# Router queries of a decoder layer: four batches at once in split halves, with the cross rows written by ScalarE

## The edit

The router's queries are computed for four batches at once, as three products of halves for each half of the depth; the router's weight is split for it, its high half by ScalarE and its low half by GpSimd. VectorE no longer writes the normalized cross rows: it computes a shift for each row (minus mean times reciprocal deviation), and ScalarE writes the rows with that shift and scale. GpSimd takes one low half of a weight for each batch, so that the fourth piece and those behind it come one batch later; the low halves of the last two pieces go from VectorE to GpSimd, and ScalarE takes their high halves after it has copied the router's scores.

```diff
-        rstd3 = sb("rstd3", [P, 1])
+        rstd3 = sb("rstd3", [P, 2])
+        shift3 = sb("shift3", [P, 2])
...
+        wqr_hi = at("wqr_hi", "pT", 1024, [P, KC, P], f32r)
+        wqr_lo = at("wqr_lo", "pT", 1024 + KC * P, [P, KC, P], f32r)
...
             def cross_rstd(b):
                 pool.wait_ge(s["var3_ready"], b + 1)
-                nc.gpsimd.tensor_tensor(rstd3[:, :], var3[:, :], power[:, 0:1], ALU.pow).then_inc(s["rstd3_ready"], 1)
+                nc.gpsimd.tensor_tensor(rstd3[:, b % 2:b % 2 + 1], var3[:, :], power[:, 0:1], ALU.pow
+                                        ).then_inc(s["rstd3_ready"], 1)
 
             cross_rstd(0)
             wide_low(0)
             pair_terms(2, 0)
             wide_low(1)
             pair_terms(2, 1)
+            low(wqr_lo[:, :, :], wqr_sb[:, :, :], wqr_hi[:, :, :], (s["wqr_hi_ready"], 1), "wqr_lo_ready")
             cross_rstd(1)
             attn_rstd(B - 1)
             pair_terms(3, 0)
             x2_low(0)
             pair_terms(3, 1)
             wide_low(2)
-            wide_low(3)
-            for b in range(2, B):
+            for b in range(2, B - 1):
                 cross_rstd(b)
                 if b + 2 < B:
                     pair_terms(b + 2, 0)
-                if b < B - 1:
-                    x2_low(b - 1)
+                x2_low(b - 1)
                 if b + 2 < B:
                     pair_terms(b + 2, 1)
-                if b < B - 1:
-                    wide_low(b + 2)
-            for b in (B - 2, B - 1):
-                wide_low(b + 3)
-                x2_low(b)
-            wide_low(NP - 1)
+                wide_low(b + 1)
+            cross_rstd(B - 1)
+            x2_low(B - 2)
+            wide_low(B)
+            x2_low(B - 1)
+            for i in range(B + 1, NP):
+                wide_low(i)
             fl = "p c e -> p (c e)"
             low(deT_lo[:, :, :].rearrange(fl), deT[:, :, :].rearrange(fl), deT_hi[:, :, :].rearrange(fl),
                 (s["deT_hi_ready"], 1), "deT_lo_ready")
+            for i in range(NP, NW):
+                w, hi, lo = wide[i]
+                low(lo, w, hi, (s["weights_hi_ready"], i + 1), "ue_lo_ready")
...
-                    act.wait_ge(s["route_query_in_psum"], b - 1)
...
+            def cross_out(b):
+                act.wait_ge(s["shift3_ready"], b + 1)
+                nc.scalar.activation(x2[:, b, :], res2[:, b % 2, :], ACT.Identity, bias=shift3[:, b % 2:b % 2 + 1],
+                                     scale=rstd3[:, b % 2:b % 2 + 1]).then_inc(s["x2_ready"], 1)
+
+            def route_cols(g):
+                act.wait_ge(s["route_query_in_psum"], g + 1)
+                if g == 0:
                     act.wait_ge(s["route_queries_zeroed"], 2)
 
-                cols = qm[:, 2 * P * b:2 * P * (b + 1)].rearrange("p (t e) -> p t e", e=2)
+                cols = qm[:, 2 * TG * P * g:2 * TG * P * (g + 1)].rearrange("p (t e) -> p t e", e=2)
                 for e in range(2):
-                    nc.scalar.copy(cols[64 * e:64 * e + 64, :, e], ps[64 * e:64 * e + 64, 7, 0:P]
+                    nc.scalar.copy(cols[64 * e:64 * e + 64, :, e], ps[64 * e:64 * e + 64, 7, :]
                                    ).then_inc(s["route_queries_ready"], 1)
...
             wide_high(0)
             wide_high(1)
+            act.wait_ge(s["loaded_wqr"], 16)
+            nc.scalar.copy(wqr_hi[:, :, :], wqr_sb[:, :, :]).then_inc(s["wqr_hi_ready"], 1)
             act.wait_ge(s["avT_in_psum"], B)
             nc.scalar.copy(avT[:, :, :], avT_ps).then_inc(s["avT_ready"], 1)
             cross_query_rows(3)
+            cross_out(0)
             x2_cols(0)
+            cross_out(1)
             wide_high(2)
-            wide_high(3)
-            act.wait_ge(s["loaded_de"], 16)
-            nc.scalar.copy(deT_hi[:, :, :], deT[:, :, :]).then_inc(s["deT_hi_ready"], 1)
             for b in range(2, B):
                 if b + 2 < B:
                     cross_query_rows(b + 2)
-                for i in wide_at(b):
-                    wide_high(i)
+                if b == 2:
+                    act.wait_ge(s["loaded_de"], 16)
+                    nc.scalar.copy(deT_hi[:, :, :], deT[:, :, :]).then_inc(s["deT_hi_ready"], 1)
+                else:
+                    cross_out(b - 1)
+                wide_high(b + 1)
                 x2_cols(b - 1)
-                route_cols(b - 2)
+                if b == B - 2:
+                    route_cols(0)
+            cross_out(B - 1)
+            wide_high(B + 1)
 
             def gate_silu(u):
                 act.wait_ge(s["gate_up_in_psum"], u + 1)
...
                 g, m = divmod(u, FM)
                 nc.scalar.copy(hT_hi[:, m, 512 * g:512 * (g + 1)], gs[:, u % 3, :]).then_inc(s["hidden_hi_ready"], 1)
 
+            x2_cols(B - 1)
             gate_silu(0)
-            x2_cols(B - 1)
-            route_cols(B - 2)
-            route_cols(B - 1)
+            wide_high(B + 2)
+            route_cols(1)
             gate_silu(1)
             hidden_high(0)
-            for i in range(NP, NW):
-                wide_high(i)
+            wide_high(B + 3)
             routing_scores(0)
             routing_scores(1)
             act.wait_ge(s["toep_ready"], H)
...
             act.wait_ge(s["x_bias_ready"], B)
             for k in range(TK):
                 nc.scalar.mul(rank_w[:, k, :], ident_bf[:, :], float(TK - k)).then_inc(s["rank_weights_ready"], 1)
+            for i in range(NP, NW):
+                wide_high(i)
 
...
-            def cross_out(b):
+            def cross_shift(b):
                 dve.wait_ge(s["rstd3_ready"], b + 1)
-                V.tensor_scalar(x2[:, b, :], res2[:, b % 2, :], mv3[:, 0:1], rstd3[:, :], ALU.subtract, ALU.mult
-                                ).then_inc(s["x2_ready"], 1)
+                V.tensor_scalar(shift3[:, b % 2:b % 2 + 1], mv3[:, 0:1], rstd3[:, b % 2:b % 2 + 1], -1.0, ALU.mult,
+                                ALU.mult).then_inc(s["shift3_ready"], 1)
...
             attn_norm(B - 1)
-            cross_out(0)
+            cross_shift(0)
             cross_products(2, 1)
             cross_res(1)
             attn_res(B - 1)
             cross_products(3, 0)
-            cross_out(1)
+            cross_shift(1)
             attn_out(B - 1)
             cross_products(3, 1)
             for b in range(2, B):
                 cross_res(b)
                 if b + 2 < B:
                     cross_products(b + 2, 0)
-                cross_out(b)
+                cross_shift(b)
                 if b + 2 < B:
                     cross_products(b + 2, 1)
 
...
             dve.wait_ge(s["consts_ready"], 3)
             hidden(0)
             hidden(1)
-            for i in range(NP, NW):
-                w, hi, lo = wide[i]
-                dve.wait_ge(s["weights_hi_ready"], i + 1)
-                V.tensor_tensor(lo, w, hi, ALU.subtract).then_inc(s["ue_lo_ready"], 1)
...
-            def route_query(b):
-                pe.wait_ge(s["x2T_ready"], 2 * b + 1)
-                if b >= 1:
-                    pe.wait_ge(s["route_queries_ready"], 2 * b)
+            def route_query(g):
+                pe.wait_ge(s["x2T_lo_ready"], TG * (g + 1))
+                if g == 0:
+                    pe.wait_ge(s["wqr_lo_ready"], 1)
                 else:
-                    pe.wait_ge(s["loaded_wqr"], 16)
-                for c in range(KC):
-                    last = M(ps[:, 7, 0:P], wqr_sb[:, c, :], x2T[:, b % 2, c, :], start=(c == 0), stop=(c == KC - 1))
-                last.then_inc(s["route_query_in_psum"], 1)
+                    pe.wait_ge(s["route_queries_ready"], 2 * g)
+                ts = slice(TG * g, TG * (g + 1))
+                split_products(ps[:, 7, :], [
+                    (wqr_hi[:, c, :], wqr_lo[:, c, :], x2T_hi[:, c, ts, :].rearrange("p b t -> p (b t)"),
+                     x2T_lo[:, c, ts, :].rearrange("p b t -> p (b t)")) for c in range(KC)]
+                    ).then_inc(s["route_query_in_psum"], 1)
 
             conv(2 * B - 2, 0)
             cross_queries(0)
...
                     x2_transpose(0)
                 cross_sum(b, 1)
                 x2_transpose(b - 1)
-                route_query(b - 2)
+                if b == B - 3:
+                    route_query(0)
 
             def routing(i):
 
                 if i == 0:
                     pe.wait_ge(s["loaded_key"], 32)
-                    pe.wait_ge(s["route_queries_ready"], 2 * B)
+                    pe.wait_ge(s["route_queries_ready"], 4)
                 for t in range(4 * i, 4 * i + 4):
                     for a in range(2):
                         c0 = (t % 4) * 2 * NK + a * NK
...
                 if u == 1:
                     pe.wait_ge(s["x2_ready"], B)
                 if u == 2:
-                    pe.wait_ge(s["route_queries_ready"], 2 * B)
+                    pe.wait_ge(s["route_queries_ready"], 4)
                 if u >= 3:
                     pe.wait_ge(s["hidden_ready"], u - 2)
```

(16 more changed lines are left out.)

## The computation

```python
x = layernorm(x + attention(x, ...))              # 16 heads, causal, 8 batches of 128 x 256
x = layernorm(x + cross(ctx, ctx, x, taps, D))    # long convolution of ctx products, times x
# feed-forward part, on the rows of x
queries = (x @ W_q).reshape(2, n, 64)             # W_q is 256 x 128: two rows of x fill one row of the router
routing = einsum('tnd,tdk->tnk', queries, keys)
scores2, idx2 = top_k(routing, 8)                 # then the best 8 of 64 sums, and the experts' rows
mlp = silu(x @ gate_w) * (x @ up_w) @ down_w
x = layernorm(x + mlp + experts)
```

## Where the time went without the edit

| what | before |
|---|---|
| median of three runs | 250.67 us |
| profiled execution, its own time | 250.62 us |
| span in the profile | 248.9 us |
| TensorE busy | 232.9 us (94%) |
| VectorE busy | 189.4 us (76%) |
| GpSimd busy | 142.6 us (57%) |
| ScalarE busy | 125.4 us (50%) |
| mean granted TensorE clock | 0.988 |
| chain that ended last: TensorE, VectorE, GpSimd, ScalarE | 67%, 11%, 9%, 5% |

### Profiler output for the unedited kernel

How to read it: one execution, slowest core, us unless ns; L and a number is a source line. 1 busy time by engine, 2 the same in 40 slices (tenths; PEclk the granted TensorE clock), 3 DMA queues, 4 the chain that set the end, 5 groups by cost and what they waited for, 6 DMA issues and landing times.

```text
span 248.9 us, 5616 instructions
## 1 busy us (share of the span) xinstructions
PE 232.9 (94%) x2117; PEld 191.0 (77%) x2117; DVE 189.4 (76%) x474; ACT 125.4 (50%) x297; POOL 142.6 (57%) x213
## 2 busy tenths in 40 slices
PE   7597999999999999999799999999999999999991
PEld 2464777686867675779699978888887889999990
DVE  3486979798789855799779528999999976767654
ACT  2367576858586776545553677433683422111100
POOL 3857476868494959865877891222436663444301
PEclk9999999999999999999989999999999999999997
DMA  6996000000000017430000000000000000000011
GB/s 165 390 350 185 4 3 3 3 3 0 3 3 0 4 38 303 144 111 3 1 0 3 0 4 0 1 0 0 3 1 0 0 3 0 21 24 21 24 40 44
DMA packets 9210, 11.84 MB, mean 48 GB/s; under 512 B 864, under 2 KB 8032, under 8 KB 9184
## 3 DMA queue, kind: packets, MB, share of 16 engines
q1 hardware_dynamic: 8896, 11.21, 13.5%
q10 hardware_dynamic: 288, 0.27, 0.6%
HBM read 10.43 MB, written 1.05 MB: 46 GB/s over the span
## 4 chain that ended last, share of the span: by engine, by line
PE 67%; DVE 11%; POOL 9%; ACT 5%; issue 5%; DMA 1%; POOLq 0%; ACTq 0%; DVEq 0%
PE ps L1226 10%; PE ps L1228 10%; PE ps L1227 10%; PE ps L1366 7%; PE ps L1236 6%; PE ps L1440 5%; PE ps L1329 3%; PE ps L1350 3%; POOL pT L448 2%; PE ps L1313 2%; ACT xnT L606 2%; PE ps L1463 2%; PE ps L1510 1%; PE ps L1572 1%; ACT qT_hi L641 1%
## 5 line engine op out<-in xcount | busy, mean ns | idle before, releaser
L448 POOL TENSOR_SCALAR_AFFINE_SELECT pT<-pT 128x512 f32<-128x512 f32 x32 | 23.7, 765 | 24.9 <-ACT pT L650 24.9
L1366 PE MATMUL ps<-kv,toep 128*128 128x288 f32 x96 | 30.0, 422 | 0.2 <-ACT Y L663 0.2
L573 POOL TENSOR_TENSOR hT_lo<-gs,hT_hi 128x512 fp32r<-128x512 f32 x9 | 12.2, 1355 | 30.3 <-ACT hT_hi L803 30.3
L921 DVE TENSOR_REDUCE negmax<-ps 128x4 bf16<-128x512 f32 x32 | 19.9, 683 | 1.8 <-PE ps L1285 1.8
L663 ACT COPY Y<-ps 128x320 f32<-128x320 f32 x32 | 14.4, 448 | 13.3 <-PE ps L1366 13.2
L650 ACT ACTIVATE pT<-ps 128x512 f32<-128x512 f32 x32 | 17.3, 601 | 4.6 <-PE ps L1313 4.6
L1366 PEld LDWEIGHTS ps<-kv,toep 128*128 128x128 f32 x96 | 16.2, 189 | 4.3 <-issue 1.8
L798 ACT ACTIVATE gs<-ps 128x512 f32<-128x512 f32 x16 | 9.6, 600 | 19.6 <-PE ps L1228 19.6
L568 POOL TENSOR_TENSOR rstd<-var,power 128x1 f32<-128x1 f32 x8 | 4.4, 549 | 25.4 <-DVE var L1180 25.4
L853 ACT CAST cT_hi<-ps 128x512 fp32r<-128x512 f32 x8 | 4.7, 586 | 27.8 <-PE ps L1572 27.8
L1226 PE MATMUL ps<-down_hi,hT_lo 128*128 128x256 f32 x64 | 18.2, 284 | 0.0
(11 more groups left out here) (218 smaller groups left out, 738.7 us busy)
## 6 DMA issues: line engine op xcount, KB each, us to landing
toep<-in_L_xattn_ssm_kernel SPq DMA_DIRECT2D x4, 512.0 KB, 9.4
kk<-in_ctx SPq DMA_DIRECT2D x1, 1152.0 KB, 9.7
gate_sb<-in_L_ffn_gate_w SPq DMA_DIRECT2D x1, 1024.0 KB, 5.1
up_sb<-in_L_ffn_up_w SPq DMA_DIRECT2D x1, 1024.0 KB, 8.4
down_sb<-in_L_ffn_down_w SPq DMA_DIRECT2D x1, 1024.0 KB, 5.6
out<-y_out SPq DMA_DIRECT2D x8, 128.0 KB, 1.7
x_sb<-in_x SPq DMA_DIRECT2D x1, 768.0 KB, 11.1
deT<-in_L_ffn_down_embed SPq DMA_DIRECT2D x1, 512.0 KB, 7.1
```

The source lines that it names most:

```text
L448: nc.gpsimd.affine_select(out=pT[:, r, :, :, :].rearrange("p t e q -> p (t e) q"), in_=pT[:, r, :, :, :].rearrange("p t e q -> p (t e) q") ...
L573: nc.gpsimd.tensor_tensor(hT_lo[:, m, 512 * g:512 * (g + 1)], gs[:, u % 3, :], hT_hi[:, m, 512 * g:512 * (g + 1)], ALU.subtract).then_inc( ...
L921: V.tensor_reduce(negmax[:, r, 0:KC * 2], sc_ps[:, r, :].rearrange("p (h k) -> p h k", k=P), AX.X, ALU.max, negate=True).then_inc(s["max_r ...
L1366: last = M(conv_ps.rearrange("p (b n) -> p b n", n=NPR)[:, :, 0:NU], toep[:, h, d * P:(d + 1) * P], kv[:, h // 2 % 2, k, h % 2, :, :, :].r ...
```

## Forecast, written ahead of the run

Cross stage bound by VectorE's waits, with GpSimd, until about 122 us, then TensorE alone to the feed-forward products; first products 3.8 us earlier, 0.5 us given back, 3.3 us less: 247.4 us, range 245.4 to 249.6.

## Timing with the edit

The edit cost 1.1% of the run time.

The changed kernel takes 252.91 us (median of 11 runs, 251.41 to 253.44) against 249.35 us for the kernel before (11 runs, 249.04 to 250.79): a ratio of 1.0108, 95% interval [1.0085, 1.0131], so it is 1.1% slower. The executions of either kernel fall into two groups that differ in TensorE's mean granted clock, before 249.0 to 249.5 us (0.993 to 0.996, clocks of the runs beside the experiments) and 250.4 to 250.9 us (0.988 to 0.990), after 251.4 to 251.5 us (0.996 to 0.997) and 252.9 to 253.4 us (0.989 to 0.993), and both profiles are of the longer group.

A forecast was written before the change was run, and what follows sets the result against it.

The forecast's parts named there:

- With one low half per batch VectorE's wait goes, and most of TensorE's stop and its lower clock go.: Cross stage: power starts about 1.25 us earlier; VectorE's 1.12 us wait and most of TensorE's 1.71 us stop go.
- The hand-over through ScalarE stops TensorE before each transposition.: Cross stage, strongest rival: clock falls each time, six batches lose 0.6 us each, ending about 251.5 us; no separate chance given.
- 0.5 us is given back at the second group: Second query group: waits for the last low half of the columns, puts 1.4 us on TensorE where 1.1 us stood.
- What follows is TensorE's and moves along: After the second query group: the work is TensorE's and simply shifts earlier, leaving 3.3 us less in total.
- The 1.2 us at the lower clock are gained.: Cross stage, TensorE's 28 sums after its stop (4.29 us against 3.13, clock 0.91): most of 1.2 us should go.

## Afterwards

### Why the prediction was wrong

It forecast 247.4 us (245.4 to 249.6), faster by over 1% with 0.64; the kernel became 1.1% slower, 252.91 against 249.35 us.

**The main cause.** While TensorE makes the 16 gate and up pieces, VectorE multiplies each of them (a hidden piece), GpSimd or VectorE takes its low half, and between these VectorE finds the router's best keys, batch by batch, with a small conversion of their indices each time. In the changed kernel the third of these conversions begins at 156.82 us, 0.14 us after GpSimd has begun the low half of a hidden piece, and is blocked until that has ended: 1.19 us for 0.17. With nothing changed but that GpSimd waits for this conversion, the kernel takes 248.58 us, 4.3 us less. And in a variant that is on time (248.60 us, GpSimd's low half of the down embedding taken early), two small maxima on VectorE ahead of that conversion, half a microsecond, give 252.10 us.

Once late, VectorE stays late. Against that on-time variant of 248.60 us, the fourth hidden piece comes 1.33 us later (158.52 against 157.19), the ninth 1.83 (171.91, 170.08), the tenth 2.91 (178.35, 175.44), the 15th 3.61 (194.15, 190.54). Every second conversion then meets the next low half of GpSimd (0.79 us for 0.17), because ScalarE releases GpSimd at TensorE's pace of 5.6 us for two pieces and VectorE with the block takes that same 5.6 us (4.98 on time, from 157.19 to 162.17 us): it has no slack to catch up. Between the ninth and the tenth piece the sums of the best scores are blocked by 1.1 us (1.78 for 0.68), and behind the tenth two longer blocks (1.24 us for 0.22 and 1.70 for 0.69) stand where the on-time variant has two shorter ones (1.11 us for 0.18 and 0.57 for 0.17), 0.7 us more. TensorE, which had been ahead, waits 1.18 and 2.67 us for hidden pieces. Without a fall of the clock that ends at 251.4 to 251.5 us (the 4 of the changed kernel's 11 runs with a mean clock of 0.996 and more, and 251.28 in the execution with the two maxima that kept 1.00); with the clock at 0.86 in the stretch with the stop, at about 252.9 us. So some 2.9 of the 4.3 us are VectorE's delay, and the rest is TensorE's clock after the stop.

**The steps of the prediction.**

- *With one low half per batch VectorE's wait goes, and most of TensorE's stop and its lower clock go.* Right in the traces: that wait of VectorE (1.12 us) is gone, TensorE's stop went from 1.71 us to 0.50 and 0.83, the granted clock of the stretch from 0.91 to 1.00, and the first gate and up products start 3.1 us earlier (3.8 forecast), held 0.37 us by the last low half of the up weight (0.3 forecast). What of this is the clock alone stands below.
- *The hand-over through ScalarE stops TensorE before each transposition.* The rival that the prediction named, with 251.5 us, did not come: two stops, 1.33 us together, and no fall of the clock there. That the kernel became slower, and by more than that rival said, has another cause.
- *0.5 us is given back at the second group, the router's queries of the last four batches.* It was 1.0: the router's score products start only 2.3 us earlier, and the products behind them 2.1.
- *What follows is TensorE's and moves along.* This is the step that failed: it was priced at nothing, and the lost order of the two engines cost 4.3 us. The chain of waits of one execution showed TensorE without a gap, and VectorE beside it, 86% and 92% busy in two stretches of 12 us, was taken to have room. The change sent GpSimd's reads into it: the down embedding's low half began at 149.0 us, where the router's scores come at 148.6, instead of at 147.7 ahead of scores at 151.0, and the up embedding's two low halves came at 152.6. The prediction priced none of these moves.
- *The 1.2 us at the lower clock are gained.* Counted where most runs do not lose them, so this term was too large as well. The profile read was of an execution of 250.62 us, and the forecast was counted from 250.67 us, the median of three runs; 8 of the 11 runs took 249.0 to 249.5 us (0.993 to 0.996 in later runs of that length). One profile shows such an execution with the same cross stage: the kernel before with only the last two weight pieces moved, 249.49 us. TensorE makes the same stop of 1.71 us there, but the granted clock behind it is 1.00, the 28 sums take 3.13 us for 4.29, and the first gate and up product starts 17.1 us after the stop where it was 18.6. So 1.5 of the 3.1 us are there only against the execution that was profiled. From that profile, the stop (start, us, engine, line, operation, [idle before <-releaser]) and the busy time of the stretch behind it, the granted clock third from the end:

```profile
122.95 0.41 PE L1452 MATMUL ps<-ident,xb_sb 128*128 128x128 f32 x2 [1.71 <-ACT x2T_hi L737]
```

```profile
123.00:141.00 18.00, 17.91 (x151) 17.26 (x152) 15.06 (x38) 10.72 (x34) 15.33 (x22) 1.00 0.00 1
```

With VectorE on time, the rest of the change is worth 0.8 us (248.58 against 249.38 us), against 3.3 forecast. In the traces 2.1 us carry through to the first expert product (193.40 us before, 191.28 in the variant of 248.60 us), and 1.5 of them are the clock, which most runs of the kernel before do not lose.

Moving the up embedding's low halves from VectorE to GpSimd brought nothing by itself: alone on the kernel before it gives 249.46 against 249.49 us. The Trainium skill, page "Perfetto Trace Analysis", section "Optimizing Scalar/DVE Operations", warns that offloading between these two engines might not help because of the shared port. The outcome agrees, with 0.84 us of block in one operation for 1.28 us of work taken away; but TensorE had no gap in that part of the kernel before (12.00 of 12 us busy), so the run does not show that the port is the reason.

### What to carry to other kernels

Before an engine is given an earlier start, look at the busiest neighbour behind it, not only at the chain: here an engine at about 90% fell into a slower rhythm for 0.3 us of delay (its third conversion at 156.82 instead of 156.50 us) and stayed there. In these traces blocks between VectorE and GpSimd do not show as idle time but as operations of one form with unequal durations, so compare the longest with the median of each form (here 1.87 and 0.17 us). Where two operations of the two engines come close in time, an explicit wait that fixes which goes first can be worth more than the work it delays (4.3 us here). And a profile is one execution: before a fall of the clock in it is priced, compare its time and mean clock with those of the other runs.

### What the runs showed that was not expected

- Margins of 0.13 to 0.4 us decide about 4 us: VectorE's third conversion of indices starts 0.13 us ahead of GpSimd's low half in two kernels that lose nothing, 0.14 us behind it in the changed kernel and 0.39 us behind it in the one with the two maxima.
- The largest block, 1.70 us of VectorE's first conversion behind the down embedding's low half, costs nothing where it stands: taking it away only lengthens VectorE's next wait from 0.55 to 2.24 us. It mattered through the 0.3 us by which the following low half got shorter.
- The same stop of TensorE is not always followed by a lower clock: with a stop of 2.67 us the granted clock of the stretch (188 to 200 us) is 0.86 in one profile and 1.00 in another, and the times differ by 1.7 us (252.98 and 251.28). With the stop of 1.71 us in the cross stage it is 0.91 and 1.00 (250.62 and 249.49 us).
